# Second attention of a two-layer macaron block: the causal mask moved from TensorE into the instruction of VectorE that takes the maximum

### What does this kernel compute?

```python
b, s, _ = hidden_states.shape                          # 2, 1024
q = (hidden_states @ Wq.T).reshape(b, s, NH, HD).transpose(0, 2, 1, 3)
k = (hidden_states @ Wk.T).reshape(b, s, NKV, HD).transpose(0, 2, 1, 3)
v = (hidden_states @ Wv.T).reshape(b, s, NKV, HD).transpose(0, 2, 1, 3)
k_rep, v_rep = jnp.repeat(k, g, axis=1), jnp.repeat(v, g, axis=1)
scores = jnp.einsum('bhqd,bhkd->bhqk', q, k_rep)
scores = jnp.where(causal, scores, neg)
attn = jax.nn.softmax(scores, axis=-1)
out = jnp.einsum('bhqk,bhkd->bhqd', attn, v_rep)
return out.transpose(0, 2, 1, 3).reshape(b, s, NH * HD) @ Wo.T + bo
```

### Which lines change?

`scores` makes no mask matmul. `maximum` uses one instruction that adds a row of mask (zeros, and the triangle at its end) to the scores, multiplies by -1, writes that back over the scores in PSUM, and takes the minimum of what it wrote, which is the negated maximum. The first attention has had this instruction for its diagonal blocks (L1687). `exp` then works with a scale of -1. Its wait goes through `wait_apart`, which computes the register first and puts a wait that is always met ahead of the real one. The mask row grows from 512 to 1024 columns and takes the place of a table (`lnb`) that is read once at the start, so GpSimd adds that table before it builds the mask.

```diff
--- before.py
+++ after.py
@@ -79,7 +79,11 @@
         xTf = sb("xTf", [PART, KD, CHUNK])
         rows = sb("rows", [PART, 1 + 2 * BLOCKS, DIM])
         B2_0, BO, B2_1, GAIN = 0, 1, 2, 2 + BLOCKS
-        lnb = sb("lnb", [PART, BLOCKS - 1, DIM])
+        lnb_in = ExitStack()
+        lnb = sb("lnb", [PART, BLOCKS - 1, DIM], f32, lnb_in)
+        lnb_in.close()
+        past_lnb = sb("past_lnb", [PART, 2 * TPC * DIM], mybir.dt.uint16)
+        mask_row = sb("mask_row", [PART, SEQ], bf16)
         b1 = sb("b1", [PART, (1 + BLOCKS) * HT])
         gT = sb("gT", [PART, BLOCKS * KD])
         bT = sb("bT", [PART, BLOCKS * KD])
@@ -94,8 +98,7 @@
         rowsum = sb("rowsum", [PART, 2, QT])
         rowinv = sb("rowinv", [PART, 2, QT])
         ident_b = sb("ident_b", [PART, PART], bf16)
-        mask_row = sb("mask_row", [PART, CHUNK], bf16)
-        mask_b = mask_row[:, CHUNK - PART:CHUNK]
+        mask_b = mask_row[:, SEQ - PART:SEQ]
         steps_b = sb("steps_b", [PART, STEPS], bf16)
 
 
@@ -936,13 +939,9 @@
                     n = min(CHUNK, width - bank * CHUNK)
                     dst = ps[:, base + bank, 0:n]
                     q, k = slice(qt * PART, (qt + 1) * PART), slice(bank * CHUNK, bank * CHUNK + n)
-                    diagonal = bank == qt // 4
                     for x3, (qp, kp) in enumerate(PARTS):
                         last = nc.tensor.matmul(dst, q_sb[:, h % 2, qp, q], k_sb[:, kp, k],
-                                                start=x3 == 0, stop=x3 == 2 and not diagonal)
-                    if diagonal:
-                        last = nc.tensor.matmul(ps[:, base + bank, n - PART:n], ident_b[:], mask_b,
-                                                start=False, stop=True)
+                                                start=x3 == 0, stop=x3 == 2)
                 last.then_inc(s_ready, 1)
 
             def transpose(h, m):
@@ -1031,7 +1030,7 @@
 
                 wait(act, pt_ready, 12 * (u - 1) + (12 if qt >= 4 else 4))
                 nc.scalar.activation(p_rows(qt), score_view(qt), ACT.Exp,
-                                     bias=negmax[:, h % 2, qt:qt + 1],
+                                     bias=negmax[:, h % 2, qt:qt + 1], scale=-1.0,
                                      accum_out=rowsum[:, h % 2, qt:qt + 1]).then_inc(exp_done, 1)
 
             def high(h, m):
@@ -1076,9 +1075,11 @@
             i, b, g = group_of(i1)
 
             def maximum(h, qt):
-                dve.wait_ge(s_ready, QT * (GROUP * i + h) + qt + 1)
-                nc.vector.tensor_reduce(negmax[:, h % 2, qt:qt + 1], score_view(qt), AX.X, ALU.max,
-                                        negate=True).then_inc(max_ready, 1)
+                wait_apart(dve, (s_ready, QT * (GROUP * i + h) + qt + 1))
+                scores, width = score_view(qt), (qt + 1) * PART
+                nc.vector.tensor_tensor_reduce(scores, scores, mask_row[:, SEQ - width:SEQ], -1.0, -MASKED,
+                                               ALU.add, ALU.min, negmax[:, h % 2, qt:qt + 1])\
+                    .then_inc(max_ready, 1)
 
             def inverse(h, qt):
                 dve.wait_ge(exp_done, QT * (GROUP * i + h) + qt + 1)
@@ -1685,7 +1686,7 @@
                     for m in range(blocks):
                         part, to = src[:, m * width:(m + 1) * width], at + m * (GROUP * QT + 4)
                         last = nc.vector.tensor_tensor_reduce(
-                            part, part, mask_row[:, CHUNK - width:CHUNK], -1.0, -MASKED,
+                            part, part, mask_row[:, SEQ - width:SEQ], -1.0, -MASKED,
                             ALU.add, ALU.min, nmx[:, g % 2, to:to + 1])
                     last.then_inc(ring_free, 1)
 
@@ -1856,13 +1857,13 @@
             pool.wait_ge(tab_loaded, 32)
             pool.wait_ge(rows_loaded, 48)
             pool.wait_ge(lnb_loaded, 48)
-            nc.gpsimd.tensor_copy(ident_b[:], ident[:]).then_inc(ident_ready, 1)
-            nc.gpsimd.memset(mask_row[:, 0:CHUNK - PART], 0.0)
-            nc.gpsimd.tensor_copy(mask_b, rb[:, 0, 0:PART]).then_inc(ident_ready, 1)
-            nc.gpsimd.tensor_copy(steps_b[:], steps_raw).then_inc(ident_ready, 1)
             nc.gpsimd.tensor_tensor(rows[:, B2_1 + 1:B2_1 + BLOCKS, :], rows[:, B2_1 + 1:B2_1 + BLOCKS, :],
                                     lnb[:], ALU.add).then_inc(rows_ready, 1)
             pool.wait_ge(rows_ready, 1)
+            nc.gpsimd.tensor_copy(ident_b[:], ident[:]).then_inc(ident_ready, 1)
+            nc.gpsimd.memset(mask_row[:, 0:SEQ - PART], 0.0)
+            nc.gpsimd.tensor_copy(mask_b, rb[:, 0, 0:PART]).then_inc(ident_ready, 1)
+            nc.gpsimd.tensor_copy(steps_b[:], steps_raw).then_inc(ident_ready, 1)
             for k in range(PHASES):
                 p = phase(k)
                 if k == 1:
```

### Where does the old version spend its time?

The page is one execution under the profiler, slowest core; times in us unless marked ns, Lnnn a source line. Parts: engine busy times, 40 slices in busy tenths (PEclk is TensorE's granted clock), DMA queues, the critical chain, the costliest instruction groups (busy, mean ns, idle before and its releaser), DMA issues. The chain is left out here.

```text
span 2538.7 us, 48646 instructions
## 1 busy us (share of the span) xinstructions
PE 2481.0 (98%) x16252; PEld 2078.8 (82%) x16252; DVE 1837.7 (72%) x4242; ACT 1385.0 (55%) x2451; POOL 402.5 (16%) x330
## 2 busy tenths in 40 slices
PE   7999999999999999999999999999999999999999
PEld 6865554898888888888888888888887888888888
DVE  6788887677777776677767777677787777777773
ACT  5425667555555555555555555555556555555553
POOL 0031000011221221320101101011001222122120
PEclk9999999999999999999999999999999999999999
DMA  4064340000000000000000000000000000000000
GB/s 167 9 158 69 54 83 6 30 34 26 8 34 16 17 33 8 13 21 1 22 1 21 21 1 21 1 21 21 0 34 24 11 34 33 1 33 33 0 9 25
DMA packets 19613, 73.37 MB, mean 29 GB/s; under 512 B 3856, under 2 KB 8848, under 8 KB 16144
## 3 DMA queue, kind: packets, MB, share of 16 engines
q1 hardware_dynamic: 18448, 71.52, 10.0%
q0 software_dynamic: 1024, 0.13, 0.0%
HBM read 60.89 MB, written 10.49 MB: 28 GB/s over the span
## 5 line engine op out<-in xcount | busy, mean ns | idle before, releaser
L406 PEld LDWEIGHTS ps<-w,hid 128*128 128x128 f32 x5376 | 699.2, 190 | 58.2 <-DVE rb L487 12.7
L406 PE MATMUL ps<-w,hid 128*128 128x256 f32 x5376 | 719.6, 283 | 3.5 <-issue 1.7
L349 PE MATMUL ps<-xT,w 128*128 (+1 forms) x2688 | 703.8, 397 | 2.8 <-ACT xT L432 2.8
L571 DVE TENSOR_TENSOR hid<-gel,hid 128x512 fp32r<-128x512 f32 x448 | 405.4, 915 | 329.4 <-ACT hid L447 321.0
L441 ACT ACTIVATE gel<-ps,b 128x512 f32<-128x512 f32 x448 | 306.9, 685 | 548.8 <-issue 540.9
L349 PEld LDWEIGHTS ps<-xT,w 128*128 128x128 f32 x2688 | 476.6, 189 | 81.6 <-issue 4.0
L447 ACT ACTIVATE hid<-gel 128x512 fp32r<-128x512 f32 x448 | 272.9, 622 | 0.0
L967 PE MATMUL ps<-pT,v_sb 128*128 128x512 f32 (+3 forms) x1152 | 261.1, 357 | 2.6 <-DVE pT L1091 2.6
L941 PE MATMUL ps<-k_sb,q_sb 128*128 128x512 f32 (+3 forms) x1152 | 251.9, 351 | 0.6 <-DVE q_sb L1109 0.5
L1080 DVE TENSOR_REDUCE negmax<-ps 128x1 f32<-128x128 f32 (+7 forms) x256 | 192.3, 752 | 76.3 <-PE ps L944 75.1
L1041 ACT ACTIVATE pT<-ps 128x512 fp32r<-128x512 f32 (+3 forms) x384 | 178.1, 489 | 104.4 <-PE ps L954 104.4
(11 more groups left out here) (152 smaller groups left out, 2921.8 us busy)
## 6 DMA issues: line engine op xcount, KB each, us to landing
wraw<-in_wffn SPq DMA_DIRECT2D x12, 2048.0 KB, 7.7
wraw<-in_w_a SPq DMA_DIRECT2D x8, 1280.0 KB, 5.5
qk_dram<-rope_hl SPq DMA_DIRECT2D x16, 512.0 KB, 3.5
xT<-qk_dram SPq DMA_DIRECT2D x48, 128.0 KB, 5.7
x<-in_x SPq DMA_DIRECT2D x4, 512.0 KB, 9.4
xb<-in_wffn SPq DMA_DIRECT2D x2, 1024.0 KB, 8.2
rot<-in_rot SPq DMA_DIRECT2D x1, 2048.0 KB, 15.1
xb<-in_wffn SPq DMA_DIRECT2D x1, 2048.0 KB, 15.2
```

What stands on the lines that cost most here:

```text
L349: last = nc.tensor.matmul(ps[:, HPS + j % 4, :], w[par][:, wp, 0, k * HIDDEN + j * PART:k * HIDDEN + (j + 1) * PART], xT[:, xp, k, bass.ds ...
L406: last = nc.tensor.matmul(y_ps[:, t, :], hid[:, hp, j % 4, t * PART:(t + 1) * PART], w[par][:, wp, 1, j * DIM:(j + 1) * DIM], start=j == 0 ...
L571: nc.vector.tensor_tensor(hid[:, 1, j % 4, :], gel[:, j % 4, :], hid[:, 0, j % 4, :].bitcast(f32), ALU.subtract).then_inc(low_done, 1)
```

### How long did it take before?

| | |
|---|---|
| median of three runs | 2542.38 us |
| the three runs | 2548.61, 2540.39, 2542.38 us |
| span of the profiled execution | 2538.7 us |
| PE busy | 2481.0 us (98%), 16252 matmuls |
| DVE (VectorE) busy | 1837.7 us (72%) |
| ACT (ScalarE) busy | 1385.0 us (55%) |
| POOL (GpSimd) busy | 402.5 us (16%) |
| `maximum`, L1080 | 256 instructions, 192.3 us |
| mask matmul, L944 | 256 instructions, 59.1 us of modelled busy time |

### Did it help?

The edit saved 0.5% of the run time.

The changed kernel took 2536.49 us, the median of 20 runs (2527.90 to 2545.27), and the kernel before 2548.01 us in 20 runs beside it (2540.39 to 2564.04). The ratio is 0.995, with a 95% interval of 0.9934 to 0.9966: about 12.7 us less by that ratio (the two medians differ by 11.5 us). Runs whose mean granted clock was 0.998 or more differ by some 12.5 us too: 2527.90 to 2530.27 us after (five runs), 2540.42 to 2543.25 us for the kernel before (nine runs, timed beside the first four experiments).

The account below looks back on a forecast made before the run. The prediction took TensorE to bound the second attention. From 2542.4 us it subtracted 10 us for the masks and added 4 us of returned waits, giving 2536 us, with a range of 2524 to 2552 us.

Parts of the forecast that it names:

- TensorE sets the pace in the second attention: Second attention: of 740 us TensorE is busy for 728.17 us, VectorE for 546.52 us and ScalarE for 414.20 us.
- A mask costs TensorE 0.04 us, 10 us in all: Score matmuls on TensorE: removing 256 mask matmuls of about 0.04 us each gains 10 us, all on the path.
- VectorE gets 163 ns more for each maximum, 42 us in all: Maximum on VectorE: masked form plus accumulator read adds 163 ns each, about 42 us over 256, still below TensorE.
- About 4 us of it return as waits of TensorE: Second attention: later maxima delay exponentials, low parts, transposes and products, giving about 4 us in all of TensorE waits.
- Most of VectorE's extra time is hidden: Second attention: products run a few tenths of a microsecond behind the low parts, hiding most of each 0.16 us delay.
- The strongest way to the other side: VectorE packed during the next head's scores: half of 42 us on the path, about 2553 us; no separate chance given.
- The start of GpSimd costs nothing: Kernel start: GpSimd's work is reordered, which should cost nothing.

Follow-up runs that it names:

- the first four experiments: Kernel before without masks, 2525.29 us; changed kernel with masks put back, 2550.76 us; changed kernel with a VectorE copy more, 2546.84 us; kernel before with each mask twice, 2564.04 us.

### Why the time came out where it was predicted: too small a gain, taken from too low a start

The main cause of the result is the mask matmuls that TensorE no longer makes. Taking them out alone shortens the second attention by 18.2 us (813.5 to 795.3 us, and the time by a ratio of 0.9914); VectorE's masked maximum with its split wait, with the matmuls kept, lengthens it by 5.1 us. The two parts add up to 13.1 us less; the whole change shortens the second attention by 12.8 us (813.5 to 800.7 us), and the time by about 12.7 us (ratio 0.995, 0.9934 to 0.9966).

**The time.** 2536 us was predicted and 2536.49 us measured. But the prediction subtracted 6 us from 2542.4 us, the median of three runs; the median of 20 runs of the same kernel was 2548.01 us. The direction was right and the effect was about twice the forecast one. The agreement to half a microsecond is luck of the starting level.

**TensorE sets the pace in the second attention.** This held: it is busy for 785.48 of 802.10 us after the change.

**A mask costs TensorE 0.04 us, 10 us in all.** This is the mis-sized term: it measured 0.071 us, 18.2 us. The prediction compared three score matmuls with their mask (0.82 us) with three products without one (0.78 us), and stopped at the start of the next matmul. That much held: by the starts of the single records a mask takes 0.044 us at its own place, 11.3 us in all. What the prediction left out is the matmul behind the mask, which takes 0.040 us longer to the start of the next, 10.2 us in all; 3.0 us of the two come back as waits elsewhere. Behind a mask the weight load of the following matmul starts 83 ns after the first matmul's start, elsewhere in the stream of 512 columns 3 ns. Behind a transpose of 128 columns it is 83 ns too, so the bf16 type of the mask is not needed for it; why the load is late was not isolated. A second mask right behind the first costs only 0.045 us.

**VectorE gets 163 ns more for each maximum, 42 us in all.** This failed. The prediction added the row of the accumulator read (140 ns) to that of the instruction. In the trace the read starts together with the next instruction, and from a masked maximum of 512 columns to the next instruction it is 0.62 us, against 0.61 us for the plain one; over the five widths that can be compared in every head the difference is 8 to 9 ns. VectorE's busy time in the second attention grew by 6.5 us. The Trainium skill, VectorE: DVE Perf Modes, section "Two Vector instructions with no wait between them", says that an operation that also writes out its accumulator is two instructions. The trace agrees with its two rows (701 and 142 ns at 512 columns), and it also shows that they are not to be added up.

**About 4 us of it return as waits of TensorE.** The size was near (5.1 us), by another way. It is mostly not VectorE's load that comes back but the start of one maximum in eight. The maximum of five key blocks starts 0.42 us after its last score matmul, against 0.31 us with the plain instruction and no masks, and behind it on VectorE stands the low part of the context, for which an output projection waits. At that projection stand 3.7 of the 5.4 us between the changed kernel and the one without masks; where the rest stands was not traced. The kernel without masks, with nothing but the wait split off its plain maximum, took 2.1 us longer in the second attention than without the split, some 0.3 us of it on a short dip of the clock. With the context's low part moved ahead of that maximum in the changed kernel, the second attention fell by 6.0 us, to 794.7 us; that also took away some 2.9 us of waiting that the kernel without masks has at the same place.

**Most of VectorE's extra time is hidden.** This was too hopeful. With a copy that really holds VectorE 0.133 us longer for each maximum, 34 us in all, 11.4 us came back, about a third, where the forecast had a tenth (4 of 42 us). Had the 42 us been real, at that share some 14 us would have come back (an estimate) and the change would have gained only about 4 us. The strongest way to the other side that the prediction named, half of the 42 us on the path, was nearer to that than its own sum; it did not come about because the 42 us were not there.

**The start of GpSimd costs nothing.** This held: in the three traces that have the new start and a clock of 1.00 from 200 to 240 us, the second attention began at 1129.4 us (masks kept), 1128.2 us (a copy more) and 1128.3 us (the context's part moved), against 1128.4 us before.

### What carries over to other kernels?

Price a small matmul in a full stream of TensorE by leaving it out over the whole stretch, or at least by the matmul behind it as well as its own place. Read what an instruction holds an engine for from its start to the start of the next, since a short row behind it may lie beside its successor. Where a few microseconds come back, look for the one place in the loop where the waiting engine stands behind an item that need not come first: here one swap in VectorE's order gave back 6.0 us, where the new instruction and its wait had cost 5.1 us.

### What did the runs show of the hardware?

- A masked maximum with its accumulator read (142 ns) takes VectorE only 0.01 us longer from start to start than a plain maximum of the same size (0.62 against 0.61 us at 512 columns).
- A wait split off from its instruction starts the maximum of five key blocks 0.07 us later after its last score matmul than the same wait inside the instruction (0.38 against 0.31 us).
- A bf16 mask matmul of 128 columns in a stream of float32r matmuls costs 0.071 us of the length of the stretch, and a second one behind it 0.045 us. The Trainium skill, TensorE: Matmul & The Clock Gate, section "Step-by-step: what each phase is for", says that the gap of matmuls back to back is their number of columns in cycles; at 2.4 GHz that makes 53 ns for 128 columns, 13.7 us for 256 (an estimate). The two measurements, 18.2 and 11.6 us, lie on either side of it.
- Behind that mask the next matmul of 512 columns takes 0.31 us to the start of the one after it, where 0.23 us is usual in the stream; behind a transpose of 128 columns it is 0.31 us too, and behind a float32r product of 128 columns 0.28 us. The weight load in between starts 83, 83 and 53 ns after the matmul of 512 columns, where 3 ns is usual.
- The mean granted clock of TensorE (1.00 is 2.4 GHz, 0.50 is 1.2 GHz) fell to 0.56 from 200 to 240 us in the profiled run of the changed kernel, and to 0.55 in the one without mask matmuls and with the old start of GpSimd, after stretches in which TensorE had been busy for 39.24 and 39.03 of 40 us; in the run of before it was 1.00 there, after 39.26 of 40 us busy. Why it fell in some runs was not studied.
